# Masking keys with a matrix product, splitting a bias on GpSimd, and two changes of order in a fused attention stage

**Trace summary.** One profiled execution on the slowest core, in us unless ns is written; L12 is line 12 of the kernel. 1 busy time (PEld: TensorE's weight loads), 2 busy tenths in 40 slices (PEclk: granted clock), 3 DMA queues, 4 the chain that ended last, 5 costly groups with the idle time before them and its releaser, 6 DMA issues.

```text
span 572.9 us, 6610 instructions; the slowest of 8 cores (569.1 to 572.9 us)
## 1 busy us (share of the span) xinstructions
PE 489.4 (85%) x2000; PEld 322.4 (56%) x2000; DVE 455.7 (80%) x671; ACT 256.2 (45%) x422; POOL 350.9 (61%) x322
## 2 busy tenths in 40 slices
PE   4886849989399988785999999898899979988797
PEld 3553525464255454233776777675676556756575
DVE  0699897979999998966589868887867787888733
ACT  0352424352324262313445565444355724544986
POOL 3449779997929998900356676668585636555100
PEclk7898798989889998997799999998999988999799
DMA  8710100010101000100000000000000000000001
GB/s 226 250 38 1 37 2 5 33 37 1 38 0 38 0 0 2 37 0 1 0 1 1 0 2 0 1 1 1 1 1 1 1 0 2 0 2 0 1 1 37
DMA packets 3074, 11.42 MB, mean 20 GB/s; under 512 B 416, under 2 KB 1008, under 8 KB 2784
## 3 DMA queue, kind: packets, MB, share of 16 engines
q1 hardware_dynamic: 2448, 9.84, 5.6%
q0 software_dynamic: 304, 0.51, 0.4%
q10 hardware_dynamic: 288, 0.66, 0.4%
HBM read 10.49 MB, written 0.52 MB: 19 GB/s over the span
## 4 chain that ended last, share of the span: by engine, by line
PE 44%; DVE 33%; issue 11%; ACT 5%; POOL 4%; DMA 2%; DVEq 0%; ACTq 0%; POOLq 0%
PE bank L1309 5%; PE bank L1310 5%; PE bank L1311 5%; PE bank L1173 4%; DVE work L1875 3%; DVE work L1589 3%; PE bank L1161 3%; DVE work L1884 3%; PE bank L1083 2%; DMA shape_c<-in_shape_c 2%; POOL h_lo L621 2%; PE bank L1340 2%; DVE work L1660 2%; DVE prod_b L1655 2%; PE bank L1156 1%
## 5 line engine op out<-in xcount | busy, mean ns | idle before, releaser
L621 POOL TENSOR_TENSOR h_lo<-work,h_hi 128x512 fp32r<-128x512 f32 x81 | 105.3, 1302 | 121.0 <-ACT h_hi L863 113.3
L937 ACT ACTIVATE work<-bank,vec 128x512 f32<-128x512 f32 x81 | 55.6, 686 | 86.3 <-PE bank L1311 86.0
L1875 DVE SCALAR_TENSOR_TENSOR work<-bank,vec,work 128x512 f32<-128x512 f32 x81 | 60.8, 750 | 30.6 <-ACT work L937 18.9
L1309 PE MATMUL bank<-t_hi,w_lo 128*128 128x512 f32 x162 | 79.9, 493 | 0.0
L1310 PE MATMUL bank<-t_lo,w_hi 128*128 128x512 f32 x162 | 66.2, 409 | 0.0
L1311 PE MATMUL bank<-t_hi,w_hi 128*128 128x512 f32 x162 | 66.0, 407 | 0.0
L523 POOL TENSOR_TENSOR x<-work 128x1024 f32<-128x1024 f32 x26 | 53.1, 2043 | 18.4 <-issue 6.8
L863 ACT ACTIVATE h_hi<-work 128x512 fp32r<-128x512 f32 x81 | 50.6, 625 | 25.4 <-DVE work L1884 15.9
L523 POOL TENSOR_TENSOR work<-work 128x1024 f32<-128x1024 f32 x23 | 53.1, 2326 | 13.4 <-ACT work L695 9.3
L1884 DVE TENSOR_TENSOR work<-work,bank 128x512 f32<-128x512 f32 x72 | 49.5, 687 | 13.1 <-PE bank L1340 9.7
L1173 PE MATMUL bank<-work,shape_c 128*128 128x512 f32 x60 | 30.7, 636 | 12.1 <-DVE work L1655 11.3
(11 more groups left out here) (325 smaller groups left out, 1126.4 us busy)
## 6 DMA issues: line engine op xcount, KB each, us to landing
xT<-in_keys_x SPq DMA_DIRECT2D x8, 512.0 KB, 3.6
x<-in_token_x SPq DMA_DIRECT2D x1, 1792.0 KB, 23.1
x<-in_w_moe SPq DMA_DIRECT2D x1, 1728.0 KB, 18.4
x<-in_token_x SPq DMA_DIRECT2D x1, 512.0 KB, 10.0
tern_w<-in_tern_w SPq DMA_DIRECT2D x1, 512.0 KB, 3.4
out<-work SPq DMA_DIRECT2D x4, 128.0 KB, 1.9
w_l<-in_w_l SPq DMA_DIRECT2D x1, 458.0 KB, 23.0
shape_c<-in_shape_c ACTq DMA_DIRECT2D x1, 384.0 KB, 12.0
```

The source lines that it names most:

```text
L621: pl.tensor_tensor(h_lo[v % DEEP][:], hid[v % DEEP], h_hi[v % DEEP][:].bitcast(F32), ALU.subtract).then_inc(s("h_lo_done"), 1)
L937: a.activation(silu[v % DEEP], bank[:, v % 2, :], ACT.Silu, bias=vcol("b1", u) if u < PAIRS else vcol("sb1")).then_inc(s("silu_done"), 1)
L1309: mm(to, w_lo[:, blk, :], hi, start=start, stop=False)
L1875: v_.scalar_tensor_tensor(upb[v % DEEP], bank[:, 2 + v % 2, :], vcol("b3", u) if u < PAIRS else vcol("sb3"), silu[v % DEEP], ALU.add, ALU. ...
```

**Timings so far.**

| What | Value |
|---|---|
| Median of 3 runs | 576.11 us (575.58 to 576.67) |
| Profiled execution, its own time | 576.48 us |
| Its span, slowest core | 572.9 us |
| Busy over the span: PE, DVE, ACT, POOL | 489.4, 455.7, 256.2, 350.9 us |
| Busy in 140 to 165 us: PE, DVE, POOL | 16.36, 24.48, 18.85 us |
| Busy in 190 to 215 us: PE, DVE, POOL | 22.56, 23.55, 23.47 us |
| Granted TensorE clock in those two stretches | 0.80, 1.00 |

**Task.**

```python
# attention (16 heads of 8), then a layer norm of x + attention
q = softmax(q, -1) * Hs ** (-0.5)
k_exp = exp(k - max(k, axis=2, keepdims=True))
k_exp_cumsum = cumsum(k_exp, axis=2)
kv_cumsum = cumsum(einsum('bhtc,bhtd->bhtcd', k_exp, v), axis=2)
kv = kv_cumsum / (k_exp_cumsum[..., None] + 1e-09)
xo = einsum('bhtc,bhtcd->bhtd', q, kv)
...
# mixture of 16 experts, 2 of them per token; b2 is the "down bias"
for e in range(E):
    h = silu(xf @ w1[e].T + b1[e]) * (xf @ w3[e].T + b3[e])
    y = y + gatew[:, e:e + 1] * (h @ w2[e].T + b2[e])
```

**Patch.** Wrapped keys: a constant tile holds, for each wrapped position, a large negative number, and for each batch but the first TensorE adds it to the keys with one more product for each half, over the columns of position r = 0 of each group of eight only, so that the exponential gives zero there; VectorE's `mask_keys` is gone. Down bias: VectorE computes only the mean, after tile 1; GpSimd subtracts it and makes the three parts, one at the start of each of three turned tiles. Key sums: ScalarE copies the sums at the wanted positions before it takes the next batch's exponential, where it had copied them after that and the query exponential. Early sum: in a turned tile's first window TensorE adds the three single products first and the early sum (`upto`) last, where it had begun with the early sum.

```diff
@@ -36,6 +36,7 @@
 GATE_EPS = 1e-10
 TERN_EPS = 1e-5
 LOW = -3.0e38
+WRAPPED = 1.0e30
 
 NEWTON = 3
 ROOT_MAGIC = float(0x5F3759DF)
@@ -162,6 +163,7 @@
         cmat_r = sb("cmat_r", [P, P], F32R)
         ident16 = sb("ident16", [P, P], BF16)
         sel = sb("sel", [PARTS * KP, PAIRS, P], BF16)
+        wrapped = sb("wrapped", [P, BLOCK])
         eps_c = sb("eps_c", [P, 1])
         eps_in = sb("eps_in", [P, 1])
         one_c = sb("one_c", [P, 1])
@@ -538,9 +540,23 @@
 
                 outer(NO, r, odd[r - 1]).then_inc(s("early_done"), 1)
 
+            def split_down_bias(part):
+
+                rows = slice(0, PARTS * KP)
+                if part == 0:
+                    pool.wait_ge(s("b2_mean"), 1)
+                    link(pl.tensor_scalar(b2_tmp[rows, :], b2_raw[rows, :], wmean[rows, 51:52], None, ALU.add))
+                link(pl.tensor_copy(b2_part[:, part, :], b2_tmp[rows, :]))
+                if part < PARTS - 1:
+                    link(pl.tensor_tensor(b2_tmp[rows, :], b2_tmp[rows, :], b2_part[:, part, :], ALU.subtract))
+                else:
+                    pool.sem_inc(s("b2_split"), 1)
+
             def turned_outers(t):
 
                 n = t - NO
+                if 0 < n <= PARTS:
+                    split_down_bias(n - 1)
                 ge(pool, s("window_ps"), 2 * (CH * (t - 2) + 1) if n >= 2 else 0)
                 acc = upto[t % 2]
                 link(outer(t, 0, acc))
@@ -807,8 +823,6 @@
                     query_exp(1)
                     weights_high(0)
                     weights_high(1)
-                if more and t + 1 >= NO:
-                    sums_at_queries(t + 1)
                 if t:
                     evac_xo(t - 1)
                 if ahead and t >= NO:
@@ -835,6 +849,8 @@
                     evac_kexp(t + 2)
                 if more:
                     query_scaled(t + 1)
+                if ahead:
+                    sums_at_queries(t + 2)
                 if t + 3 < NF:
                     key_exp(batch_of(t + 3))
                 if ahead:
@@ -1070,7 +1086,13 @@
 
                 ge(pe, s("val_done"), 0 if b == 0 else b + 1)
                 for h in range(2):
-                    t_ = mm(bank[:, 2 + h, :], wk, xT[0][:, h * TILE:(h + 1) * TILE], start=True, stop=True)
+                    to = bank[:, 2 + h, :]
+                    t_ = mm(to, wk, xT[0][:, h * TILE:(h + 1) * TILE], start=True, stop=True)
+                    if b:
+
+                        pe.wait_ge(s("wrapped_done"), 1)
+                        t_ = mm(to.rearrange("p (r j) -> p j r", j=J)[:, 0, :], jmat, wrapped[:, h * CH:(h + 1) * CH],
+                                start=False, stop=True, skip_group_check=True)
                 t_.then_inc(s("kT_ps"), 1)
 
             def values(t):
@@ -1104,7 +1126,7 @@
                 if t == 0:
                     pe.wait_ge(s("qsh_done"), 1)
                 ge(pe, s("zs_done"), t)
-                pe.wait_ge(s("keys_masked"), b + 1)
+                pe.wait_ge(s("kexpT_done"), b + 1)
                 for i, half in list(enumerate(key_parts(t)))[parts[0]:parts[-1] + 1]:
                     ge(pe, s("kexp_done"), parts_before[t] + i)
                     for c in range(CH):
@@ -1150,17 +1172,15 @@
                     pe.wait_ge(s("kv_done"), g + 1)
                 elif c == 0:
 
-                    pe.wait_ge(s("upto_done"), t - NO + 1)
-                    for h, at in enumerate(halves):
-                        ge(pe, s("prod_done"), 2 * (g - 1) + h + 1)
-                        mm(bank[:, h, :], tri, upto[t % 2][:, at], start=True, stop=False)
-
                     for w in range(1, WANT):
                         pe.wait_ge(s("place_done"), LATE * (t - NO) + BLOCK - WANT + 1 - EARLY + w)
                         for h, at in enumerate(halves):
-                            t_ = mm(bank[:, h, :], before, product_at(t, w)[:, at], start=False, stop=(w == WANT - 1))
-                            if w == WANT - 1:
-                                t_.then_inc(s("window_ps"), 1)
+                            if w == 1:
+                                ge(pe, s("prod_done"), 2 * (g - 1) + h + 1)
+                            mm(bank[:, h, :], before, product_at(t, w)[:, at], start=(w == 1), stop=False)
+                    pe.wait_ge(s("upto_done"), t - NO + 1)
+                    for h, at in enumerate(halves):
+                        mm(bank[:, h, :], tri, upto[t % 2][:, at], start=False, stop=True).then_inc(s("window_ps"), 1)
                     return
                 for h, at in enumerate(halves):
                     to = bank[:, h, :]
@@ -1350,6 +1370,8 @@
 
                     now = sum(unit < v + LAG for _, _, unit, spare in SIDE if spare)
                     ge(pe, s("spare_read"), now)
+                    if t == 0:
+                        pe.wait_ge(s("b2_split"), 1)
                     mm(to, cmat_r[:], t_hi[k][:], start=True, stop=False)
                     mm(to, cmat_r[:], t_lo[k][:], start=False, stop=False)
                     for part in range(PARTS):
@@ -1572,18 +1594,14 @@
                 dve.wait_ge(s("kmax_done"), 2 * b + 1)
                 v_.tensor_scalar(kmin, kmax, -1.0, None, ALU.mult).then_inc(s("kmax_done"), 1)
 
-            def mask_keys(b):
+            def wrapped_keys():
+
+                dve.wait_ge(s("small_in"), 16 * 7)
+                v_.tensor_scalar(wrapped[:], kept, 1.0, WRAPPED * P, ALU.subtract, ALU.mult).then_inc(s("wrapped_done"), 1)
+
+            def key_sums(b):
 
                 dve.wait_ge(s("kexpT_done"), b + 1)
-                if b == 1:
-                    dve.wait_ge(s("small_in"), 16 * 7)
-                mask = kept if b else one_c[:].broadcast_to([P, BLOCK])
-                v_.tensor_tensor(kexpT[:, 0:BLOCK], kexpT[:, 0:BLOCK], mask, ALU.mult).then_inc(
-                    s("keys_masked"), 1)
-
-            def key_sums(b):
-
-                dve.wait_ge(s("keys_masked"), b + 1)
 
                 ge(dve, s("z_ps"), 0 if b == 0 else b + NO - 1)
                 v_.tensor_tensor_scan(zT, one_c[:].broadcast_to([P, T]), kexpT, 0.0, ALU.mult, ALU.add).then_inc(
@@ -1683,17 +1701,12 @@
                 link(v_.tensor_scalar(wmean[:, 24:24 + UNITS], wmean[:, 8:8 + UNITS], -1.0 / P, None, ALU.mult))
                 v_.tensor_tensor(down, down, wide(wmean[:, 24:24 + UNITS], P), ALU.add).then_inc(s("down_centred"), 1)
 
-            def split_down_bias():
+            def mean_down_bias():
 
                 rows = slice(0, PARTS * KP)
                 dve.wait_ge(s("small_in"), 16 * 7)
                 link(v_.reduce_sum(wmean[rows, 50:51], b2_raw[rows, :], axis=AX))
-                link(v_.tensor_scalar(wmean[rows, 51:52], wmean[rows, 50:51], -1.0 / P, None, ALU.mult))
-                link(v_.tensor_scalar(b2_tmp[rows, :], b2_raw[rows, :], wmean[rows, 51:52], None, ALU.add))
-                for part in range(PARTS):
-                    link(v_.tensor_copy(b2_part[:, part, :], b2_tmp[rows, :]))
-                    if part < PARTS - 1:
-                        link(v_.tensor_tensor(b2_tmp[rows, :], b2_tmp[rows, :], b2_part[:, part, :], ALU.subtract))
+                v_.tensor_scalar(wmean[rows, 51:52], wmean[rows, 50:51], -1.0 / P, None, ALU.mult).then_inc(s("b2_mean"), 1)
 
             def ternary_sums():
 
@@ -1801,7 +1814,6 @@
             dve.wait_ge(s("filled"), 3)
             key_max(0)
             query_shift(0)
-            mask_keys(0)
             key_sums(0)
             query_sum(0)
             denominator(0)
@@ -1821,10 +1833,9 @@
                     keep_state(g)
                     if g == 0:
                         query_shift(1)
+                        wrapped_keys()
                         key_max(1)
                     if c == (0 if t else 1):
-                        if t + 2 < NF:
-                            mask_keys(batch_of(t + 2))
                         if more:
                             query_sum(t + 1)
                             denominator(t + 1)
@@ -1851,8 +1862,8 @@
                     if not more and c < CH - 1:
                         for op in range((0, 7, 12)[c], (7, 12, GATE_OPS)[c]):
                             gate_op(0, op)
-                if t == 3:
-                    split_down_bias()
+                if t == 1:
+                    mean_down_bias()
 
             def begin_root(what, k, var, offsets):
```

**Estimate beforehand.** It took VectorE as the busiest engine of the attention stage, with GpSimd becoming the floor in steady tiles; -7 - 3.5 + 1 - 1.5 - 2 = -13 took 576.1 to 563 us, range 557.5 to 569.

**After the run.** Run time went down by 0.79%.

The changed kernel takes 571.93 us (median), the kernel before 576.27 us: a ratio of 0.9921, 95% interval 0.9901 to 0.994. It is faster, by 4.3 us where 13 were forecast, and lies above the range of 557.5 to 569. These two medians, and the 571.9 and 568.0 us in the expectations, count every execution; the ratios, and the times given from here on, leave out those in which the cores of one die ran longer at a lower clock (571.6 us for the changed kernel).

What follows compares the result with a forecast made beforehand.

Steps and rivals of the forecast that it cites:

- The bias term: Attention stage, down bias moved off VectorE: 9.0 us lost there, less 1.5 us on GpSimd and 0.4 for the mean; net -7 us.
- The masks: Attention stage, masks off VectorE: median 1.0 us each, counted as 0.7 us for five of seven, -3.5 us.
- The products that replace the masks: Attention stage, TensorE: two extra products of four columns per batch, perhaps 0.2 us a tile, +1 us.
- The early copy: Attention stage, key sums copied in ScalarE's idle time before the exponential, shortening waits of TensorE and VectorE: -1.5 us.
- the early sum last: Attention stage: TensorE uses its 5.2 us wait for VectorE's addition; in the last tiles that gives -2 us.
- the direction: Whole kernel: faster by over 0.2%, given a chance of 0.95.
- that GpSimd would bind: Steady tiles of the attention stage: GpSimd, 23.5 us busy in 25, becomes the floor.
- that the later stages only begin sooner: Stages behind attention: they only start earlier, so the -13 us takes the kernel from 576.1 to 563 us.
- The way to the slower side: GpSimd's outer-product loop: six casts and subtractions each stretch it about 2 us, masks' time returns as waits; 578 us, slower 0.03.

**Why the prediction missed.**

**The main cause is a wait that the sum had no term for.** The change puts the first part of the bias at the head of GpSimd's loop of outer products for the turned tiles, and lets VectorE compute the mean it needs only after tile 1. GpSimd arrived there six microseconds too soon; it stood still for 6.17 us, from 84.6 to 90.8 us. With the mean computed after tile 0 instead, and nothing else different, the kernel takes 565.2 us instead of 571.6: 6.4 us, the greater part of the nearly 9 us by which the forecast of 563 was missed. The forecast priced the operations that change engine, and not the moment at which the receiving engine needs their input.

**The bias term, net -7 us, was far too large, and wrong in sign beside the other changes.** It set 9.0 us of a lengthened tile against 1.5 us of GpSimd's work and 0.4 us for the mean. Made alone on the kernel before, the move gained about 1.5 us (ratio 0.9977, interval 0.9956 to 0.9999). With the other three changes in place, it took the kernel from 566.6 to 571.6 us, +5.0; without the wait, to 565.2, -1.4, which is close to the noise (564.8 to 565.9 against 566.2 to 569.4); with GpSimd's part moved behind its loop, to 561.6, -5.0. The work in the loop cost GpSimd more than 1.5 us: its six operations last 5.3 us (0.62 + 0.29 + 0.41 + 2.28 + 0.41 + 1.28), and taking them out of the loop brought 3.6 us beyond the early mean.

**The terms were added as if each acted alone.** The sum gave 7 us to the bias and 6 to the other three changes. Those three brought 9.7 us with the bias on VectorE and 3.2 with it on GpSimd (574.8 to 571.6). The time from the outer product into `single_b` near the start of GpSimd's loop (96.65 us in the kernel before) to the same one in the last tile shows the overlap: 133.2 us before, 128.5 with those three, 123.0 with the bias move alone and 123.5 with everything. Both ways take out waits of the same engine: with the bias on VectorE and the other three changes GpSimd waited 9.7 us in this loop instead of 17.8, and with the bias move, once past the wait for the mean, 0.3 us.

**The masks, -3.5 us, rested on the wrong limit.** The forecast took GpSimd's 23.5 us busy in 25 for the new floor and credited 0.7 us in each of five tiles. The spacing of 24.5 us was itself the floor: GpSimd passes from one steady tile to the next in 24.3 to 24.6 us in every kernel tried, with or without masks on VectorE; before, 1.2 us of that were a wait, after it has none and its operations are longer instead. After the change VectorE's freed time is a wait of 10.5 us for GpSimd. The products that replace the masks were priced at +1 us, 0.2 a tile; they take TensorE 1.0 us a batch. With the bias on VectorE, putting the masks back left GpSimd's loop about as long as it was (128.96 us against 128.45) and the kernel went from 566.6 to 571.3 us. What its profiled execution shows of this lies behind that loop, on three cores, whose granted clock was 0.50, 0.75 and 0.67 from 265 to 275 us where the other five had 0.88 to 1.00 and ended some 5 us sooner. That the masks caused it is not shown.

**The early copy, -1.5 us, and the early sum last, -2 us, were undersized with the bias on VectorE.** There, putting the copy back where it was cost 6.2 us (566.6 to 572.8), putting the early sum first cost 6.3 us (to 572.9). The copy lets VectorE run ahead of GpSimd between scans (22.5 us against 24.5); with the copy moved and nothing else, GpSimd needs 31.4 us instead of 33.5 for the tile with the 11 us of the bias and 24.3 instead of 26.4 for the one before it, and its loop fell from 133.3 to about 129 us. The order of the sums acts in the last tile, where VectorE waited 2.34 us for TensorE instead of 6.44. The copy alone left the kernel at 576.6 us (ratio 1.0005): GpSimd left its loop 3.1 us earlier (236.60 against 239.68 us on core 0), but the last tile gave back 1.7 (38.4 us instead of 36.7 to the first split product of the expert stage) and the expert stage 2.7 (257.2 instead of 254.6 us on that core). Without the copy, the masks and the order brought 3.7 us (576.5 to 572.8). What the copy and the order are worth one by one beside the moved bias was not measured; together with the masks it is the 3.2 us above.

**What held:** the direction, that GpSimd would bind, and, within 2.5 us, that the later stages only begin sooner (from the first split product to the end 293.4 to 295.9 us by core, 295.6 to 296.1 before). The way to the slower side named the right engine, but through contention of 2 us for each operation: two of the six were stretched, casts of 2.28 and 1.28 us that take 0.29 outside the loop, 3.0 us in all; the greater loss came from one wait instead.

**Left open:** why the same expert stage starts at half clock on some cores and not on others. From 265 to 275 us the granted clock was 0.50 to 0.54 on all eight cores before the change (0.50 is 1.2 GHz, 1.00 is 2.4). In the changed kernel core 4 had 0.88 and ended at 565.1 us, core 7 had 0.50 and ended at 568.5. So part of the gain and of its spread goes with this clock: the slowest core is what is timed, and some 3 us of any difference here can be that. For the same reason the shares of the masks and of the early copy alone are known to no better than that.

**What to carry to other kernels.**

When work moves to another engine, look up when that engine reaches it and when its input is ready, before adding up durations: here a mean of 0.4 us, computed one tile too late, cost 6.4 us. Terms that remove waits of one and the same engine do not add up: 9.7 us for three of the changes without the fourth, 3.2 beside it. Put small helper work where the receiving engine idles (29 us here, once its loop was over), not into its loop. Find the pace of a stage from the engine that repeats at the same spacing in every version, since an engine with slack can show shorter spacings for some tiles and then wait.

**What the hardware showed that had not been expected.**

An addition of two SBUF tensors on VectorE and an outer product on GpSimd do not overlap freely in these rows: the one that starts second is stretched. Both orders stand in the changed kernel (timeline, core 7):

```profile
204.70 1.95 POOL L525 TENSOR_TENSOR x<-work 128x1024 f32<-128x1024 f32 x1
204.77 2.95 DVE L1622 TENSOR_TENSOR x<-x,single_b 128x1024 f32<-128x1024 f32 x1 [1.25 <-POOL single_b L525]
...
211.29 1.23 DVE L1625 TENSOR_TENSOR x<-x 128x1024 f32<-128x1024 f32 x1
211.40 2.93 POOL L525 TENSOR_TENSOR work<-work 128x1024 f32<-128x1024 f32 x1
```

Started 0.07 us behind the product, the addition took 2.95 us and the product 1.95; started 0.11 us ahead, the addition took 1.23 us and the product 2.93. The starts agree: GpSimd's next instruction came 1.90 us after the first of these products and 2.89 us after the second. The Trainium skill, "SBUF — State Buffer", section "SBUF: two separate sides", says that a VectorE operation with two SBUF inputs and a GpSimd operation that reads SBUF take a shared pair of ports as an exclusive lock, the first to start holding it for its whole length. By that rule one of the two must lose about the other's duration, and the four numbers agree: 1.7 us lost by the one that came second, 1.0 us in the other order. It also fits that time taken off VectorE did not shorten GpSimd's steady tiles, whose wait of 1.2 us gave way to longer operations; that step is argued from the rows and no run isolates it.

The same cast of 96 x 128 elements took GpSimd 0.29 us at best and up to 2.28 us inside the loop; on VectorE in the kernel before it took 1.85 to 2.40 us.
